# Two attention branches of eight heads share one PSUM bank, one eviction and one normalisation, and their exponents alternate in threes

## The chip, the cores and the metric

The kernel runs on all 8 cores of one Trainium2 chip. The input has 32 sequences of 256 tokens with 128 channels; each core computes 4 whole sequences (batches below) and no core talks to another. The metric is device microseconds (us) of the slowest core, the lower the better.

## The reference, cut to what matters

```python
xn = layernorm(x)
x = x + attn(xn) + ffn(xn)

def attn(x):                      # branch A: 16 heads of 8 channels
    q, k, v = heads(x @ Wq + bq), heads(x @ Wk + bk), heads(x @ Wv + bv)
    probs = softmax(where(causal_mask, -1e12, q @ k.T / 8 ** 0.5))
    return (probs @ v) @ Wm + bm

def ffn(x):                       # branch B: an attention, then experts
    x = x + attention(rmsnorm(x, w_ln1))
    return x + moe(rmsnorm(x, w_ln2))       # 8 experts, the best 2, and a shared one

def attention(x):                 # 16 heads; 32 plain channels and 32 rotated ones
    q = concat(q_nope, rope(q_rope)); k = concat(kv, rope(k_rope)); v = concat(kv, 0)
    return (softmax(where(mask, q @ k.T / 64 ** 0.5, -inf)) @ v) @ Wo
```

B's keys and values come from a latent of 16 channels, which all heads share. The kernel folds the matrices around it into the query and output weights, so B's probabilities are multiplied by the same 16 latent columns for every head.

## The kernel before, in words

`build` writes one program for five engines: PE (TensorE, matrix products), DVE (VectorE), ACT (ScalarE), POOL (GpSimd) and SP, which only issues DMAs. Each engine runs its instructions in written order and waits on semaphores. A DMA that ACT issues stands in ACT's own order; the profile shows the issuing as ACTq.

**Units.** The scores of a batch are cut into units, `UNITS` (L40): 128 keys by 128 queries by 8 heads. By the causal mask there are three for each half of the heads, so u = 0 to 2 for the first eight heads and 3 to 5 for the last eight, in each branch (`br` 0 is A, 1 is B). Units 0, 2, 3 and 5 also add the mask (`mask_pair`, four matrix products of identb and maskb). A's scores are eight products of qsA and ksA, B's six wider ones of qsB and ks. A unit's scores fill two PSUM banks.

**Every unit's scores are computed twice.** `max_pair` writes those of batch c+1 to `psm`, and DVE takes their maxima with a transposing reduction (L968). From them, through `join_max` and `max_row`, SP stores one row (A: cA into qsA, B: cB into qsB, L1742 and L1744) that subtracts the maximum inside the product. Then `exp_pair` writes those of batch c, with that row in, to `pse`, and ACT takes the exponent into one of four buffers PT (L1409).

**The loop.** c runs from -1 to 3 and k from 0 to 11; k is called a slot here, and the twelve slots of one c a pass. Slot k has exp_pair for unit k of batch c (k 0 to 5 are A's units, 6 to 11 B's) and max_pair for unit k of batch c+1. All other work is hung on slots by `if k == ...`: preparing batch c+2 (`prep_...`), the output of batch c, the tail and the experts of batches c-1 to c-3.

**The output of a batch** is made in four parts, each for one branch and eight heads. `pv_half` (L452) multiplies the exponents of three units by the values with a column of ones beside them, vA with 9 columns a head or vB with 17, as 24 products into the one bank `psv`, four heads side by side at partitions 32j. ACT's `evict` (L1420) copies the bank to OT; PE's `norm` (L478) turns it with four transposes; DVE's `norm` takes the reciprocal of the sums (L995) and multiplies (L1001). pv_half of the next part waits for the eviction of the one ahead.

**The copies.** `stack_a` copies the split queries and keys of A, 12 DMAs of 64 KB a batch, all on SP in the passes; `stack_b` copies B's queries, 6 DMAs of 256 KB: three on SP at k == 9, which wait for B's last exponent scores of the pass, and three on ACT at k == 0 of the next pass, right behind its first exponent.

**The end.** Behind the passes `moe_c`, the last pv_half, its eviction and turning, and the experts of the last two batches follow.

Of the kernel before, what the change touches and what calls it, by code (L numbers as in the profile page):

```python
# [9 lines left out]
F32 = mybir.dt.float32  # L10
# [6 lines left out]
H = 16  # L17
# [11 lines left out]
MAX_A = 62  # L29
# [27 lines left out]
def build(nc, I, out, NB):  # L57
    with ExitStack() as ctx:
# [19 lines left out]
        vA = [sb(f"vA{i}", [128, 2, H, 9]) for i in range(3)]  # L78
        vB = [sb(f"vB{i}", [128, 2, 17]) for i in range(3)]
# [19 lines left out]
        junk = sb("junk", [128, 2, 128])  # L99
# [10 lines left out]
        half = sb("half", [128, 16])  # L110
# [14 lines left out]
        rden = [sb(f"rden{i}", [128, 16]) for i in range(2)]  # L125
# [153 lines left out]
        def gp_ks(e, w, b):  # L279

            s = b % 2
            if b >= 2:
                w.wait_ge(s_ex, unit(1, b - 2, 5) + 1)
# [17 lines left out]
        SYNC_A = len(sync_a)  # L301

        def stack_a(e, w, b, copies, done):
# [5 lines left out]
            if b >= 2:  # L309
                w.wait_ge(s_ex, unit(0, b - 2, 5) + 1)  # L310
# [11 lines left out]
        def stack_b(e, w, b, copies, done):  # L322
# [3 lines left out]
            if b < 2:  # L326
                w.wait_ge(s_qz, b + 1)
            else:
                w.wait_ge(s_ex, unit(1, b - 2, 5) + 1)
# [46 lines left out]
        def _(e):  # L376
# [1499 lines left out]
```

## Time and profile before

| | us |
|---|---|
| median of 3 runs | 220.62 (220.45 to 220.81) |
| the profiled execution | 220.95 |
| its span (first to last instruction, slowest cores 3 and 6) | 219.1 |
| outside the span | 1.85 |
| spans of the cores | 216.0 to 219.1 |
| PE busy in the span | 183.0 (84%) |
| DVE busy | 158.9 (73%) |
| ACT busy | 95.6 (44%) |

The rows are of core 6, one of the two slowest. Pass -1 runs from about 24 to 53 us, pass 0 to 89, pass 1 to 127, pass 2 to 162, pass 3 to 191. "Idle" in a row is the time for which the engine stood still just before the instruction, and the name behind `<-` is what it then waited for. The granted clock is a share of 2.4 GHz: 0.5 is 1.2 GHz.

### The profile page before, as it was taken

How to read it: one execution, taken by the hardware profiler on the slowest of the kernel's cores; microseconds unless marked ns; L12 is line 12 of the kernel's file. 1: busy time of each engine (PE TensorE's matmuls, PEld its weight loads, DVE VectorE, ACT ScalarE, POOL GpSimd, SP SyncE). 2: the span in 40 equal slices, each digit the busy share in tenths (PEclk: the TensorE clock that was granted, in tenths of full speed). 3: DMA queues.
4: the chain of work that ended last, by engine and by line, in shares of the span. 5: the costliest groups of instructions: out<-in, count | busy, mean ns of one | idle time of the engine just before them, and what ended most of it. 6: DMA issues, size and time to landing. Idle time of an engine off the chain costs nothing.

```text
span 219.1 us, 5473 instructions; the slowest of 8 cores (216.0 to 219.1 us)
## 1 busy us (share of the span) xinstructions
PE 183.0 (84%) x2264; PEld 141.0 (64%) x2264; DVE 158.9 (73%) x368; ACT 95.6 (44%) x159; POOL 77.4 (35%) x94
## 2 busy tenths in 40 slices
PE   0548395967499999889999889999998999969974
PEld 0447374735388757668777567766776877658954
DVE  6699889695667885767889988568794136737693
ACT  3221224012246245476346435853555676635150
POOL 8479409189026079008146010230020230206200
PEclk9999769695559999999999999999999999999999
DMA  5975683200830310660320094000000000000000
GB/s 104 300 210 113 169 199 88 70 2 3 223 71 15 98 40 4 156 144 3 79 69 5 0 206 90 3 3 3 3 1 3 9 24 3 0 3 1 24 27 24
DMA packets 18457, 14.20 MB, mean 65 GB/s; under 512 B 6128, under 2 KB 14768, under 8 KB 18432
## 3 DMA queue, kind: packets, MB, share of 16 engines
q1 hardware_dynamic: 16576, 10.44, 19.4%
q10 hardware_dynamic: 1728, 3.15, 6.2%
q8 instruction: 18, 0.29, 0.5%
q0 software_dynamic: 128, 0.26, 0.5%
q14 instruction: 7, 0.06, 0.1%
HBM read 3.68 MB, written 0.52 MB: 19 GB/s over the span
## 4 chain that ended last, share of the span: by engine, by line
PE 59%; DVE 25%; ACT 7%; issue 4%; ACTq 2%; POOL 1%; DVEq 0%
PE ps L381 15%; PE pse L381 13%; PE psm L381 13%; PE psv L381 10%; DVE R L968 6%; ACT PT L1409 3%; PE ps L478 3%; ACTq L331 2%; ACT OT L1420 1%; DVE tc_ L939 1%; DVE rt L1055 1%; PE ps L556 1%; DVE rt L1087 1%; DVE th L1110 1%; DVE tc_ L267 1%
## 5 line engine op out<-in xcount | busy, mean ns | idle before, releaser
L968 DVE TRANSPOSE_TENSOR_REDUCE R<-psm 128x32 f32<-128x1024 f32 x42 | 52.3, 1246 | 19.4 <-PE psm L381 19.2
L1409 ACT ACTIVATE PT<-pse 128x1024 f32<-128x1024 f32 x42 | 43.0, 1024 | 32.5 <-PE pse L381 30.1
L381 PE MATMUL psm<-qsB,ks 63*128 63x512 f32 (+1 forms) x144 | 23.5, 433 | 2.4 <-DVE R L968 2.4
L381 PE MATMUL pse<-qsB,ks 64*128 64x512 f32 (+1 forms) x144 | 23.8, 437 | 0.0
L350 POOL TENSOR_TENSOR hT<-th,cbs 128x512 f32<-128x512 f32 x6 | 7.7, 1279 | 35.0 <-ACT cbs L1469 29.6
L381 PE MATMUL pse<-identb,maskb 64*128 64x256 bf16 x128 | 13.6, 295 | 6.0 <-ACT PT L1409 3.7
L1420 ACT ACTIVATE OT<-psv 128x512 f32<-128x512 f32 x16 | 9.6, 597 | 16.6 <-PE psv L381 16.6
L381 PEld LDWEIGHTS psm<-qsB,ks 63*128 63x128 f32 (+1 forms) x144 | 12.4, 190 | 5.3 <-DVE R L968 3.3
L381 PE MATMUL ps<-xs,wqx 128*128 128x256 f32 x72 | 12.5, 320 | 2.8 <-DVE wqx L1175 2.8
L381 PE MATMUL psm<-identb,maskb 64*128 64x256 bf16 x128 | 13.4, 291 | 1.6 <-DVE R L968 1.4
L381 PEld LDWEIGHTS pse<-qsB,ks 64*128 64x128 f32 (+1 forms) x144 | 12.1, 192 | 2.7 <-issue 0.6
L257 POOL TENSOR_TENSOR ts_<-ts_,pA 128x512 f32<-128x512 f32 x3 | 3.5, 1160 | 29.3 <-DVE pA L918 29.3
L381 PEld LDWEIGHTS ps<-xs,wqx 128*128 128x128 f32 x72 | 10.5, 215 | 4.6 <-DVE xs L911 3.0
L381 PE MATMUL psv<-PT,vA 128*9 128x128 f32 x384 | 12.3, 277 | 0.0
L381 PEld LDWEIGHTS pse<-identb,maskb 64*128 64x128 bf16 x128 | 3.7, 96 | 13.2 <-ACT PT L1409 6.3
L381 PE MATMUL psv<-PT,vB 128*17 128x128 f32 x384 | 12.0, 274 | 0.0
L381 PEld LDWEIGHTS psv<-PT,vB 128*17 128x17 f32 x384 | 9.8, 97 | 2.0 <-issue 1.7
L1381 ACT ACTIVATE pB<-tc_ 128x1024 fp32r<-128x1024 f32 x4 | 4.2, 1058 | 15.5 <-POOL tc_ L267 13.4
L381 PEld LDWEIGHTS psv<-PT,vA 128*9 128x9 f32 x384 | 9.8, 92 | 1.6 <-issue 0.7
L381 PE MATMUL psm<-qsA,ksA 62*128 62x128 bf16 (+1 forms) x192 | 10.7, 235 | 0.0
L1643 POOL TENSOR_TENSOR zz<-zz,yy 128x256 f32<-128x256 f32 x4 | 2.9, 729 | 21.3 <-DVE zz L1016 21.3
L381 PE MATMUL pse<-qsA,ksA 64*128 64x128 bf16 (+1 forms) x192 | 10.4, 233 | 0.0
(259 smaller groups left out, 420.2 us busy)
## 6 DMA issues: line engine op xcount, KB each, us to landing
qsB<-pB ACTq DMA_DIRECT2D x12, 256.0 KB, 5.2
qsB<-pB SPq DMA_DIRECT2D x12, 256.0 KB, 4.3
qsA<-pA SPq DMA_DIRECT2D x22, 64.0 KB, 2.1
ksA<-pA SPq DMA_DIRECT2D x22, 64.0 KB, 2.0
tables<-in_tables SPq DMA_DIRECT2D x1, 640.0 KB, 9.2
hT<-in_folds SPq DMA_DIRECT2D x1, 576.0 KB, 7.4
xs<-in_x SPq DMA_DIRECT2D x2, 256.0 KB, 6.2
out<-zz SPq DMA_DIRECT2D x4, 128.0 KB, 1.9
```

The lines of the kernel that those rows point to most:

```text
L257: e.tensor_tensor(rA[:], fA[:], pA[:, 0], ALU.subtract).then_inc(s_ra, 1)
L267: e.tensor_tensor(tc_[:, :, a], tc_[:, :, a], ts_[:, :, a], ALU.add).then_inc(s_tr, 1)
L331: e.dma_start(qsB[s][64 * i + k:64 * i + 64:ROWS_B].bitcast(F32), pB[:, k, i].bitcast(F32)).then_inc(done, 16)
L350: e.tensor_tensor(hT[:, s % 2, 2 * h:2 * h + 2, :], th[h][:].rearrange("p (f t) -> p f t", f=2), cbs[h][:].rearrange("p (f t) -> p f t", f=2),
L381: return e.matmul(o, l, r, start=start, stop=stop, skip_group_check=True)
L478: t = e.transpose(bk[:, c:c + 128], OT[n % 2][:, 256 * a + 128 * qt:256 * a + 128 * qt + 128], ident)
L556: t = e.transpose(bk[:, c:c + 128], BT[:, qt, 128 * a:128 * a + 128], ident)
L968: e.tensor_reduce(red, max_bank(b, u)[:].rearrange("p i (c q) -> p (i c) q", q=32), AX.X, ALU.max, apply_transpose=True).then_inc(s_mr, 1)
L1381: e.activation(pB_hi[:, 2:6], rot, ACT.Copy).then_inc(s_pb1, 1)
L1409: e.activation(PT[g % 4], exp_bank(b, u)[:], ACT.Exp, scale=(8.0 ** -0.5, 0.125)[br]).then_inc(s_pt, 1)
L1420: e.activation(OT[n % 2][:], PV[:], ACT.Copy).then_inc(s_ot, 1)
L1643: step(e.tensor_tensor(z, z, y, ALU.add))
```

## The change

**One bank for both branches.** The two parts of the same eight heads go to one bank. vA gets 26 columns for the first 128 keys (A's 8 values, a one, 17 zeros) and 9 for the others; vB gets 26 (9 zeros, 16 latent columns, a one). `pv_part` of A starts the bank, that of B adds to it without a wait for an eviction. So there are two evictions, two turnings and two reciprocals a batch in place of four; the two multiplications of each `norm` in DVE are L1001's two kinds, as before. `prep_v` writes its values in two instructions.

**The order of the exponents** becomes A 0-2, B 0-2, A 3-5, B 3-5 (`placed`, `order`). Since B's first unit is now in slot 3, its row is needed there and not in slot 6. The order of the maxima stays.

**The table.** Each piece has its own half slot h = 0 to 23 (slot k is h = 2k and 2k+1) in place of a slot with a fixed side. `LEAD` is 0: the two counters of the new loops run together.

**The copies.** stack_b is issued by SP alone (h = 22), ahead of B's row; of stack_a's 12 DMAs four go to ACT in passes 0 and 1 (h = 18 and 19), eight stay on SP. stack_a of batch c+2 waits for A's last exponent scores of the pass, which are now in slot 8 and not in slot 5.

```diff
-        vA = [sb(f"vA{i}", [128, 2, H, 9]) for i in range(3)]
-        vB = [sb(f"vB{i}", [128, 2, 17]) for i in range(3)]
+        vA = [[sb(f"vA{i}{k}", [128, H, n]) for k, n in ((0, 26), (1, 9))] for i in range(2)]
+        vB = [sb(f"vB{i}", [128, 2, 26]) for i in range(2)]
...
+        P_X, P_PV3, P_PV0, P_NM0, P_ROPE0, P_JOIN0, P_KK, P_NM1, P_JOIN1, P_TIN, P_QK = 1, 1, 6, 17, 12, 13, 14, 5, 3, 6, 6
...
+        S_SA, S_ROW0, S_SB, S_ROW1, S_LX, S_ST = 11, 13, 22, 22, 5, 22
...
+        def placed(br, b, u):
+
+            return 12 * b + 6 * (u // 3) + 3 * br + u % 3
+
+        def order(k):
+
+            return k // 3 % 2, 3 * (k // 6) + k % 3
...
+        act_a = copies_a[8:]
...
-                w.wait_ge(s_ex, unit(0, b - 2, 5) + 1)
+                w.wait_ge(s_ex, placed(0, b - 2, 5) + 1)
...
-            def pv_half(br, b, hh):
-
-                n = 4 * b + 2 * br + hh
+            def pv_part(br, b, hh):
+
+                n = 4 * b + 2 * hh + br
                 w.wait_ge(s_pt, 3 * n + 3)
                 released(w, ("v", "k2")[br], b)
                 w.wait_ge(s_sa, 2)
-                if n:
-                    w.wait_ge(s_ot, n)
+                if br == 0 and n:
+                    w.wait_ge(s_ot, n // 2)
...
-                        v = vA[b % 3][:, kt, h0 + i, :] if br == 0 else vB[b % 3][:, kt, :]
+                        v = vA[b % 2][kt][:, h0 + i, :] if br == 0 else vB[b % 2][:, kt, :]
                         c = 256 * a + 128 * qt
-                        t = mm(PV[32 * j:32 * j + (9, 17)[br], c:c + 128], v,
-                               PT[unit(br, b, u) % 4][:, a, 128 * j:128 * j + 128], u == 3 * hh and a == 0, True)
+                        t = mm(PV[32 * j:32 * j + (26 if br or kt == 0 else 9), c:c + 128], v,
+                               PT[placed(br, b, u) % 4][:, a, 128 * j:128 * j + 128], br == 0 and u == 3 * hh and a == 0, True)
...
-                e.tensor_reduce(vA[b % 3][:, :, :, 0:8], v, AX.X, ALU.add).then_inc(f, 1)
+                for k in range(2):
+                    t = e.tensor_reduce(vA[b % 2][k][:, :, 0:8], v[:, k], AX.X, ALU.add)
+                t.then_inc(f, 1)
...
-                dst = (AT, BT)[br][:].rearrange("p q (h r) -> p q h r", r=d)[:, :, 8 * hh:8 * hh + 8, :]
-                e.tensor_tensor(dst, v[:, :, :, 0:d], bl(rd, d), ALU.mult).then_inc(f, 1)
+                own = slice(8 * hh, 8 * hh + 8)
+                e.tensor_tensor(BT[:].rearrange("p q (h r) -> p q h r", r=16)[:, :, own, :], v[:, :, :, 9:25], bl(rd[:, :, :, 1], 16), ALU.mult)
+                e.tensor_tensor(AT[:].rearrange("p q (h r) -> p q h r", r=8)[:, :, own, :], v[:, :, :, 0:8], bl(rd[:, :, :, 0], 8), ALU.mult).then_inc(f, 1)
...
-            def evict(br, b, hh):
-
-                n = 4 * b + 2 * br + hh
-                w.wait_ge(s_pv, n + 1)
+            def evict(b, hh):
+
+                n = 2 * b + hh
+                w.wait_ge(s_pv, 2 * n + 2)
...
+                if c >= 0 and soon and h == A_SA:
+                    stack_a(e, w, n2, act_a[0:2], d_ar[n2 % 2])
+                if c >= 0 and soon and h == A_SA + 1:
+                    stack_a(e, w, n2, act_a[2:4], d_ar[n2 % 2])
...
+            for t in range(-12, 12 * NB - LEAD):
+                (c, k), (cb, kb) = divmod(t, 12), divmod(t + LEAD, 12)
+                front(c, 2 * k)
+                back(cb, 2 * kb)
+                if cb >= 0:
+                    exp_unit(order(kb)[0], cb, order(kb)[1])
+                front(c, 2 * k + 1)
+                back(cb, 2 * kb + 1)
```

**PE at the start of pass 1, from the last part of batch 0 to slot 3.** `psv` is the output bank, `qsA1` and `qsB1` are exponent scores of A and B, the line with `R01` is the turning of B's maxima, `OT1` the turning of an output part, `BT` and `AT` that of the tail. Before:

```order
L381 MATMUL psv<-PT,vB0 17x128 x24
L381 MATMUL pse<-qsA1,ksA1 128x128 x8
L381 MATMUL psm<-qsA0,ksA0 128x128 x8
L468 MATMUL ps2<-first,R01 128x128
L478 MATMUL ps0<-first,OT1 128x128 x4
L381 MATMUL pse<-identb,maskb 128x4x64 x4
L381 MATMUL pse<-qsA1,ksA1 128x128 x8
L381 MATMUL psm<-identb,maskb 128x4x64 x4
L381 MATMUL psm<-qsA0,ksA0 128x128 x8
L556 MATMUL ps1<-first,BT 128x128 x4
L560 MATMUL ps2<-first,AT 128x128 x2
```

and now:

```order
L492 MATMUL ps0<-first,R01 128x128
L405 MATMUL pse<-identb,maskb 128x4x64 x4
L405 MATMUL pse<-qsA1,ksA1 128x128 x8
L405 MATMUL psm<-identb,maskb 128x4x64 x4
L405 MATMUL psm<-qsA0,ksA0 128x128 x8
L502 MATMUL ps2<-first,OT1 128x128 x4
L405 MATMUL ps1<-xs2,wqk 128x256 x6
L405 MATMUL psv<-PT,vA10 26x128 x16
L405 MATMUL psv<-PT,vA11 9x128 x8
L580 MATMUL ps0<-first,BT 128x128 x4
L584 MATMUL ps2<-first,AT 128x128 x2
L405 MATMUL pse<-identb,maskb 128x4x64 x4
```

The turning of the output moved behind slot 2's pair, the first output part of the batch moved up from slot 4 to ahead of slot 3, and the last line opens slot 3, which is B's first exponent unit now.

**ACT from the first exponent of pass 0.** `PT` is an exponent, `xs2` the preparing of batch 2, `qsB1` a copy of stack_b, `ts_` the queries and keys of A, `OT0` an eviction. Before:

```order
L1409 ACTIVATE PT<-pse 128x1024
L1355 ACTIVATE xs2<-ps0 128x512
L331 DMA qsB1<-pB 16x8x512 x3
L1409 ACTIVATE PT<-pse 128x1024 x2
L1368 ACTIVATE ts_<-ps2,first 128x256
```

and now:

```order
L1405 ACTIVATE PT<-pse 128x1024
L1351 ACTIVATE xs2<-ps0 128x512
L1405 ACTIVATE PT<-pse 128x1024 x2
L1364 ACTIVATE ts_<-ps1,first 128x256
```

The three copies no longer stand ahead of the second exponent.

**SP at the end of pass 0.** `cA` and `cB` are the rows of maxima. Before:

```order
L1742 DMA qsA1<-cA 1x64x32 x4
L331 DMA qsB0<-pB 16x8x512 x3
L1744 DMA qsB1<-cB 1x64x64 x2
```

and now:

```order
L1735 DMA qsA1<-cA 1x64x32 x4
L351 DMA qsB0<-pB 16x8x512 x6
L1737 DMA qsB1<-cB 1x64x64 x2
```

Six copies stand ahead of B's row where three did.

## Rows read from the trace of the kernel before

**Rows 1.** The chain of work that ended last, by engine, of the profile page.
```profile
PE 59%; DVE 25%; ACT 7%; issue 4%; ACTq 2%; POOL 1%; DVEq 0%
```

**Rows 2.** Spans and mean granted TensorE clock of two cores.
```profile
core 4: 216.3 us, clock 0.961
core 6: 219.1 us, clock 0.938
```

**Rows 3.** Stretches: length, busy of PE, PEld, DVE, ACT, POOL, clock, DMA share, GB/s.
```profile
24.00:53.00 29.00, 21.21 (x155) 15.32 (x157) 24.82 (x44) 5.65 (x12) 15.34 (x20) 0.75 0.37 92
53.00:66.80 13.80, 11.01 (x147) 8.36 (x143) 7.95 (x17) 5.62 (x8) 3.63 (x4) 0.54 0.50 118
66.80:192.80 126.00, 119.18 (x1712) 89.86 (x1709) 91.51 (x207) 70.02 (x108) 34.86 (x39) 1.00 0.18 42
```

**Rows 4.** Groups by line: tile, shape, count, busy us, mean ns, idle before.
```profile
L381 PEld LDWEIGHTS psv<-PT,vB 128*17 128x17 f32 x384 | 9.8, 97 | 2.0 <-issue 1.7
L381 PEld LDWEIGHTS psv<-PT,vA 128*9 128x9 f32 x384 | 9.8, 92 | 1.6 <-issue 0.7
L1420 ACT ACTIVATE OT<-psv 128x512 f32<-128x512 f32 x16 | 9.6, 597 | 16.6 <-PE psv L381 16.6
L478 PE MATMUL ps<-first,OT 128*128 128x128 f32 x60 | 9.3, 278 | 0.8 <-ACT OT L1420 0.8
L995 DVE RECIPROCAL rden<-ps 128x16 f32<-128x16 f32 x15 | 3.6, 240 | 5.1 <-PE ps L478 4.9
L1001 DVE TENSOR_TENSOR AT<-ps,rden 128x128 f32<-128x128 f32 x8 | 2.3, 292 | 0.3
```

**Rows 5.** Timeline of PE, pass 1: start, duration, what, idle before.
```profile
95.01 0.39 PE L381 MATMUL pse<-identb,maskb 64*128 64x256 bf16 x4 [0.20 <-ACT PT L1409]
97.51 0.39 PE L381 MATMUL pse<-identb,maskb 64*128 64x256 bf16 x4
...
100.30 1.50 PE L381 MATMUL psv<-PT,vA 128*9 128x128 f32 x48
101.73 0.40 PE L381 MATMUL pse<-qsA,ksA 64*128 64x128 bf16 x8
...
113.46 0.60 PE L478 MATMUL ps<-first,OT 128*128 128x128 f32 x4
113.99 0.39 PE L381 MATMUL pse<-identb,maskb 64*128 64x256 bf16 x4
...
118.51 1.50 PE L381 MATMUL psv<-PT,vB 128*17 128x128 f32 x48
119.94 0.98 PE L381 MATMUL pse<-qsB,ks 64*128 64x512 f32 x6
122.00 0.98 PE L381 MATMUL psm<-qsB,ks 63*128 63x512 f32 x6 [1.08 <-DVE R L968]
```

**Rows 6.** Timelines of PE, ACT and DVE at the start of pass 0.
```profile
59.66 0.61 PE L381 MATMUL pse<-identb,maskb 64*128 64x256 bf16 x4 [2.79 <-ACT PT L1409]
63.06 0.61 PE L381 MATMUL pse<-identb,maskb 64*128 64x256 bf16 x4
...
55.60 2.94 ACTq L331 DMA_DIRECT2D qsB<-pB  x3
58.58 1.02 ACT L1409 ACTIVATE PT<-pse 128x1024 f32<-128x1024 f32 x1 [2.45 <-issue]
...
56.84 1.24 DVE L968 TRANSPOSE_TENSOR_REDUCE R<-psm 128x32 f32<-128x1024 f32 x1
58.51 0.19 DVE L986 TENSOR_TENSOR cB<-negm,cB 128x32 fp32r<-128x32 f32 x1
```

**Rows 7.** B's row of maxima by tile: issues with min/median/max ns, then their landing.
```profile
L1744 SPq DMA_DIRECT2D qsB<-cB x8: 463/547/907, 58.7 to 169.4; - x8
DMA to landing us min/median/max: 2.1/2.3/4.5
```

**Rows 8.** Timeline of PE behind the passes.
```profile
192.82 0.38 PE L609 MATMUL ps<-first,rt 128*16 128x128 f32 x2 [1.66 <-DVE rt L1103]
```

More of the change, by code:

```diff
@@ L808, in _ @@
+            now = 12 * NB - LEAD
             moe_c(LAST - 1)
@@ L1134, in moe_early, with back @@
+            def back(c, h):
+                b0, b1, b2, b3 = 0 <= c < NB, 1 <= c <= NB - 1, 2 <= c <= NB - 1, 3 <= c <= NB - 1
+                if b0 and h == V_NM0:
+                    norm(c, 0)
+                if b1 and h == V_NM1:
+                    norm(c - 1, 1)
+                if b1 and h == V_TAIL:
+                    tail(c - 1)
+                if b1 and h == V_EMS:
                     moe_ms(c - 1)
-                if s1 and k == K_XLO:
+                if b1 and h == V_EXLO:
@@ L1317, in _ @@
+            for t in range(-12, 12 * NB - LEAD):
+                (c, k), (cb, kb) = divmod(t, 12), divmod(t + LEAD, 12)
+                front(c, 2 * k)
+                back(cb, 2 * kb)
+                if c < NB - 1 and t >= -10:
+                    max_unit(k // 6, c + 1, k % 6)
+                front(c, 2 * k + 1)
+                back(cb, 2 * kb + 1)
             moe_hu(LAST - 1, 0)
-            norm(1, LAST, 1)
+            norm(LAST, 1)
             moe_hg(LAST - 1, 2)
@@ L1487, in moe_early, with back @@
+            def back(c, h):
+                b0, b1, b2 = 0 <= c < NB, 1 <= c <= NB - 1, 2 <= c <= NB - 1
+                if b1 and h == A_EV1:
+                    evict(c - 1, 1)
+                if b1 and h == A_SQ:
+                    moe_sq(c - 1)
+                if b0 and h == A_EV0:
+                    evict(c, 0)
+                if b1 and h == A_TAIL:
+                    tail(c - 1)
+                if b1 and h == A_EYTC:
                     moe_yt(c - 1)
-                if s1 and k == K_X:
+                if b1 and h == A_EX:
@@ L1575, in _ @@
+            for t in range(-12, 12 * NB - LEAD):
+                (c, k), (cb, kb) = divmod(t, 12), divmod(t + LEAD, 12)
+                front(c, 2 * k)
+                back(cb, 2 * kb)
+                if cb >= 0:
+                    exp_unit(order(kb)[0], cb, order(kb)[1])
+                front(c, 2 * k + 1)
+                back(cb, 2 * kb + 1)
             moe_c(LAST - 1)
-            evict(1, LAST, 1)
+            evict(LAST, 1)
             moe_th(LAST - 1, 2)
@@ L1715, in _ @@
+            for t in range(-12, 12 * NB - LEAD):
+                (c, k), (cb, kb) = divmod(t, 12), divmod(t + LEAD, 12)
+                for i in range(2):
+                    front(c, 2 * k + i)
+                    back(cb, 2 * kb + i)
             moe_h(e, w, LAST - 2, 1, s_h)
```

616 lines of the change are left out of this document (267 added, 349 removed).

## The prediction

> **What bounds the kernel now.** I read the chain of waits first: 59% of it lies on PE and 25% on DVE [rows 1], so PE's work counts, but not everywhere. The table of stretches says where [rows 3]. Over 24 to 53 us DVE is busy 24.82 of 29.00 us and PE 21.21: DVE bounds pass -1. Over 53 to 66.8 us neither is full and the granted clock is 0.54, mostly the lower level of 1.2 GHz. Over 66.8 to 192.8 us PE is busy 119.18 of 126.00 us at full clock, DVE 91.51, ACT 70.02: here a PE instruction that is gone is worth nearly its whole time, and only 6.82 us are idle. Last come the places where PE stood still: 2.79 us at 59.66, behind an exponent that itself waited 2.45 us for ACT's issuing of three copies [rows 6]; 1.08 us at 122.00 behind a reduction of DVE [rows 5]; 1.66 us at 192.82 behind the routing [rows 8].
>
> **1. Half the turnings go.** A turning of four transposes takes PE from 113.46 to 113.99, 0.53 us from its start to the next one's [rows 5]; their printed times overlap, so the 278 ns mean is not the price [rows 4]. There are 16 before and 8 after, and all eight that go (two in each of passes 0 to 3) lie in the PE-bound stretch: 8 x 0.53 = 4.2 us less.
>
> **2. Half the evictions and reciprocals go.** That is 8 x 0.60 us on ACT and 8 x 0.24 us on DVE [rows 4]. Both engines have idle time in the stretch, so I count 0. What they can still give is a shorter wait somewhere: PE's idle 6.82 us bounds it above. The split of the values' reduction adds an instruction to DVE four times, at most one reciprocal's 0.24 us each: 1.0 us, hidden likewise; its cover is DVE's 34 us of idle time there, and uncovered it costs that 1.0.
>
> **3. The products of exponents and values** keep their number. A part with 9 columns takes PE from 100.30 to 101.73, one with 17 from 118.51 to 119.94: 1.43 us both [rows 5]. No row shows 26 columns. The weight load grows by 5 ns for 8 columns [rows 4]; carried on, 256 loads of A by 17 more columns (11 ns) and 384 of B by 9 more (6 ns) would be 2.8 + 2.3 = 5.1 us if none of it were hidden. The range is 0 to +5.1, and I take 0, since from 9 to 17 the part did not lengthen. The Trainium skill's page "TensorE: Matmul & The Clock Gate", in its section on what each phase is for, says that a weight load's time scales with the column count and that loads are pulled ahead of running products. The first half speaks against the change, and the loads' own rows agree with it; by the first half alone the sum would be the 5.1 us worse, by both together it stays.
>
> **4. ACT's three copies at the start of pass 0 go to SP.** The second exponent no longer waits its 2.45 us. PE then goes on with slot 2's exponent scores at about 57.2 in place of 59.66. The maxima scores of that slot need the reduction that ends at 56.84 + 1.24 = 58.08 [rows 6], which is later than those exponent scores need but ahead of their end, so DVE takes over as the limit with little idle left: 2.4 us less. In passes 1 and 2 the same copies stood on ACT but PE was busy beside them: 0. The four copies of A that ACT issues now stand at slots 9 and 10 of passes 0 and 1, 8 issues; three issues took 2.94 us at their worst [rows 6], so two in a row are 1.0 to 2.0 us, behind a PE that has a pair and an output part to do meanwhile. I take 0, with +2 as the other end.
>
> **5. B's row is needed three slots earlier.** Its path: reduction 1.24, from there to the end of the row's arithmetic 58.70 - 58.08 = 0.62 [rows 6], first issue 0.2 later, second issue 0.55 behind it, landing 2.3 [rows 7]: 4.9 us from the end of slot 1. PE's cover in passes 1 and 2: from 95.01 to 97.51, 2.50 us, a pair, the tail's six transposes and the query and key products [rows 5], then a turning 0.53 and an output part 1.43: 4.5 us, plus the 0.2 to 0.5 that PE waits for the exponent there. So 0 to 0.4 us each. In pass 0 there is no tail and no turning, but the half clock stretches the rest: 59.66 to 63.06 is 3.40 [rows 6], with an output part of at least 1.43, 4.8 or more; there the landing was 4.5 [rows 7], so the row's path is 7.1 less the 0.9 us for which PE waits first anyway: up to 1.7 us. Six copies now stand ahead of the row on SP, at about 0.6 us each 3.7 us in all, which ends ahead of DVE's row. For the three passes together I take +0.7, of 0 to +2.5. A's row is needed in slot 0 as before but leaves SP after slot 8's copies: 0 to +0.4 in pass 0, in the same range.
>
> **6. Pass -1.** The reduction of the values leaves the middle of the pass and the row of A's maxima comes earlier. DVE bounds this pass, so up to one reduction and its wait, 1.5 us, can go; I take -0.5.
>
> **7. The end.** The routing's last steps stand at h = 20, ahead of the experts' product at h = 21 that they followed before, and the norms are fewer: the wait of 1.66 us [rows 8] should go. The last norm does B and A, +0.29 us [rows 4], before the tail's transposes. Together -1.4.
>
> **8. Lost cover.** Work taken from PE lets the ping-pong of scores, exponent and reduction show. PE's idle share in the stretch is 5.4% [rows 3]. I give back a quarter of step 1, +1.0; the ends are 0 and all 4.2.
>
> **The sum**, against the profiled execution of 220.95 (span 219.1 and 1.85 around it; the median of the runs, 220.62, is 0.3 lower, inside what I can tell): 220.95 - 4.2 - 2.4 + 0.7 - 0.5 - 1.4 + 1.0 = 214.15. I say 214.1.
>
> **Rivals.** (a) **The cover was all.** PE goes from a row of work to a row of waits on DVE's reductions, as at 122.00: step 8 is 4.2 and not 1.0. For it speaks that each slot holds a reduction of 1.24 us and an exponent of 1.02; against it, that DVE and ACT are idle 34 and 56 us of the 126. It gives 217.4. (b) **B's row holds slot 3 in every pass**, the mechanism that ends slower. The place is the first exponent scores of B in slot 3. If the six copies still move when the row is issued, its landing is not 2.3 but 4.5 or, as with 1.5 MB ahead of it, 2 us more: the path becomes 7.1 to 9.1 us against covers of 4.5 to 4.8, so 2.3 to 4.6 us in each of three passes, 7 to 14 in all in place of 0.7. It turns the sign from 7.5 us on, a wait of 2.5 a pass; its middle gives 214.1 - 0.7 + 9.5 = 222.9. Against it: in passes 1 and 2 the row landed in 2.3 with the same bytes sent shortly before, and DVE makes it no earlier now. The Trainium skill's page "DMA: Bandwidth & Descriptors", in the section on queues, rings and completion order, says that a DMA's semaphore write lands only after all earlier writes of that DMA engine, whatever the queue; by that rule moving three copies from ACT's queue to SP's changes nothing for the row. (c) **The weight loads show**: 214.1 + 5.1 = 219.2. (d) **The clock.** Core 6 has a mean clock of 0.938 and 219.1 us, core 4 0.961 and 216.3 [rows 2]. Without the stall at 57 to 59.66 the slow cores may get full clock earlier: 2.8 us less, 211.3. (e) **The moved work costs what it saves**: with the ends of steps 4, 5 and 8 the sum is 214.1 + 2 + 1.8 + 3.2 = 221.1, level within the bound below.
>
> **How the numbers follow.** Forecast 214.1: 0.56. (a) 0.16, (b) 0.07, (c) 0.03, (d) 0.13, (e) 0.05. The forecast's own range is 212 to 216. With (d) below and (a) above, the range is 210.5 to 218.5: it leaves out (b), (c), (e) and a little of each side, about 0.18. A change of 0.2%, 0.44 us, is about the least that a measurement of this kernel can tell from none. Faster by more: the forecast, (a), (c), (d), 0.88; within: 0.03, half of (e) and more; slower by more: (b) and the rest of (e), 0.09.
>
> **What the changed profile would show.** Right: four transposes eight times; PE's start-to-start of an output part still 1.43 us in both branches; no ACTq row between the first two exponents of pass 0 and no idle of 2.79 us on PE there; no wait over 0.5 us at B's first exponent in passes 1 and 2; moe_c without a wait; PE busy in the stretch of passes 0 to 3 still above 92%. Wrong: a wait on a DMA, the row of cB, at slot 3 in each pass (b); output parts of 1.6 us or more (c); the same span of the passes with more idle on PE before psm's scores (a).

## The result, and the profile of the changed kernel

The changed kernel takes **224.92 us** (median; 220.72 for the kernel before in the same runs), ratio 1.019 with a 95% interval of 1.0169 to 1.021. The forecast was 214.1, faster, with a range of 210.5 to 218.5: it is 10.8 us off and on the wrong side. Some runs of a kernel fall into a slower state of the chip with a lower clock; every ratio here is of the other runs alone, while the medians take in all, so the two can differ, as in e6. The profiled execution took 224.45 us, its span is 222.6 on core 6, and 1.85 us lie around it as before. The rows below are of core 6 again.

The page's chain by engine, which answers to [rows 1], then the spans of the two cores of [rows 2]:

```profile
PE 55%; DVE 22%; ACT 6%; DMA 4%; issue 4%; POOL 4%; SPq 2%; DVEq 0%; POOLq 0%
```

```profile
core 4: 220.2 us, clock 0.946
core 6: 222.6 us, clock 0.921
```

DMA and SP's issuing are new in the chain, 6% together, and both cores have a lower granted clock than before (0.961 and 0.938). The stretches of [rows 3], and four shorter ones (the same columns):

```profile
24.00:53.00 29.00, 20.62 (x153) 15.34 (x153) 23.46 (x43) 4.92 (x12) 14.48 (x19) 0.71 0.42 93
53.00:66.80 13.80, 7.41 (x133) 5.34 (x131) 9.13 (x19) 5.13 (x7) 5.64 (x6) 0.92 0.58 119
66.80:192.80 126.00, 118.54 (x1692) 88.65 (x1692) 88.90 (x201) 65.50 (x101) 32.34 (x35) 0.97 0.19 42
62.00:70.00 8.00, 3.06 (x32) 1.67 (x24) 0.54 (x3) 1.02 (x1) 1.82 (x2) 0.67 0.38 69
...
120.00:126.00 6.00, 3.33 (x61) 2.19 (x61) 5.62 (x17) 2.14 (x3) 2.36 (x1) 1.00 0.32 71
126.00:130.00 4.00, 4.00 (x26) 2.94 (x26) 1.96 (x4) 1.35 (x2) 0.66 (x2) 0.57 0.00 0
...
215.00:222.60 7.60, 4.80 (x18) 4.06 (x18) 1.91 (x5) 0.00 (x0) 0.00 (x0) 0.50 0.06 17
```

At 62 to 70 us PE is busy 3.06 of 8.00 us. At 120 to 126 it is busy 3.33 of 6.00 while DVE is busy 5.62, and right behind that the clock is 0.57. The last 7.6 us run at 1.2 GHz. Two places stand out in PE's timeline:

```profile
62.11 0.39 PE L405 MATMUL pse<-identb,maskb 64*128 64x256 bf16 x4
67.20 1.65 PE L405 MATMUL pse<-qsB,ks 64*128 64x512 f32 x6 [4.70 <-DMA qsB<-cB]
...
121.36 0.98 PE L405 MATMUL pse<-qsB,ks 64*128 64x512 f32 x6
125.01 0.98 PE L405 MATMUL psm<-qsB,ks 63*128 63x512 f32 x6 [2.67 <-DVE R L980]
```

The first is B's row of maxima in slot 3 of pass 0, the second DVE's reduction in slot 9 of pass 1. Neither is a matter of core 6 alone: in the same execution all eight cores wait for the row in slot 3 of pass 0, 1.16 to 4.70 us (none does in the kernel before), and all eight wait 2.67 us for the reduction. What became of the groups of [rows 4]:

```profile
L1416 ACT ACTIVATE OT<-psv 128x512 f32<-128x512 f32 x8 | 4.8, 597 | 10.8 <-PE psv L405 10.8
L502 PE MATMUL ps<-first,OT 128*128 128x128 f32 x28 | 4.6, 287 | 0.0
L1005 DVE RECIPROCAL rden<-ps 128x32 f32<-128x32 f32 x7 | 2.4, 337 | 0.8 <-PE ps L502 0.8
```

Seven of the eight turnings write `ps`, the last one `psm`. So the change does what it says: half the turnings, evictions and reciprocals are there. It is the rest that lost the time.

**Where it was lost.** The starts of ACT's exponents are milestones that both kernels share; the last column is the best version found below (e10).

| core 6, us | before | changed | e10 |
|---|---|---|---|
| first exponent of pass 0 | 53.6 | 55.2 | 51.4 |
| exponent of slot 3, pass 0 | 65.3 | 68.9 | 61.9 |
| first of pass 1 | 89.7 | 92.5 | 84.7 |
| first of pass 2 | 127.7 | 132.4 | 120.4 |
| first of pass 3 | 163.3 | 167.2 | 156.1 |
| last exponent | 190.3 | 193.2 | 182.5 |
| end of the span | 219.1 | 222.6 | 209.7 |

On core 6 the changed kernel loses 1.6 us in pass -1 and 2.0 more by slot 3 of pass 0; it wins 0.8 in the rest of that pass, loses 1.8 in pass 1, and wins 0.8 in pass 2 and 0.9 in pass 3. Core 6 of the kernel before was late itself at the first exponent. The mean over the eight cores is 52.6 us before, 55.1 changed and 52.3 in e10, so pass -1 costs 2.5 us there. By the same means slot 3 of pass 0 costs 1.7 more and pass 1 2.0, while pass 2 wins 0.8, pass 3 1.0 and the end 1.2.

### The profile page after: what moved, and what is told of

Same layout as the page of the kernel before. It is cut to its first block, busy times and chain, and to the rows that moved or that the text cites. A ratio compares the mean times of both kernels' runs of the same rounds, so it can differ in the third digit from the quotient of the medians.

```text
span 222.6 us, 5406 instructions; the slowest of 8 cores (218.6 to 222.6 us)
## 1 busy us (share of the span) xinstructions
PE 182.1 (82%) x2232; PEld 140.2 (63%) x2232; DVE 156.9 (70%) x364; ACT 91.2 (41%) x151; POOL 77.9 (35%) x98
## 4 chain that ended last, share of the span: by engine, by line
PE 55%; DVE 22%; ACT 6%; DMA 4%; issue 4%; POOL 4%; SPq 2%; DVEq 0%; POOLq 0%
PE ps L405 15%; PE pse L405 14%; PE psm L405 12%; PE psv L405 10%; DVE R L980 7%; ACT PT L1405 3%; DMA qsB<-cB 3%; SPq L351 2%; DMA xs<-in_x 2%; DVE tc_ L949 1%; ACT OT L1416 1%; POOL pB L291 1%; PE ps L502 1%; DVE rt L1090 1%; PE ps L580 1%
## 5 line engine op out<-in xcount | busy, mean ns | idle before, releaser
L405 PE MATMUL pse<-qsB,ks 64*128 64x512 f32 (+1 forms) x138 | 25.0, 472 | 4.9 <-DMA qsB<-cB 4.7
L405 PE MATMUL ps<-xs,wqx 128*128 128x256 f32 x72 | 13.6, 341 | 2.8 <-DVE wqx L1227 2.8
L405 PEld LDWEIGHTS ps<-xs,wqx 128*128 128x128 f32 x72 | 11.5, 236 | 4.8 <-DVE xs L921 3.0
L405 PE MATMUL psv<-PT,vA 128*26 128x128 f32 (+1 forms) x384 | 12.1, 274 | 0.3 <-ACT PT L1405 0.3
L405 PE MATMUL psv<-PT,vB 128*26 128x128 f32 x384 | 12.1, 274 | 0.0
L405 PEld LDWEIGHTS psv<-PT,vA 128*26 128x26 f32 (+1 forms) x384 | 9.8, 100 | 2.6 <-issue 1.5
L286 POOL TENSOR_TENSOR tc_<-tc_,ts_ 128x512 f32<-128x512 f32 x6 | 7.7, 1276 | 8.3 <-DVE ts_ L951 8.3
L405 PEld LDWEIGHTS psv<-PT,vB 128*26 128x26 f32 x384 | 9.9, 105 | 1.0 <-issue 0.2
L405 PE MATMUL psm<-qsA,ksA 62*128 62x128 bf16 (+1 forms) x184 | 9.8, 229 | 0.8 <-DVE R L980 0.8
L980 DVE TRANSPOSE_TENSOR_REDUCE R<-pse 128x32 f32<-128x1024 f32 x6 | 7.4, 1239 | 3.8 <-PE pse L405 3.8
```

Source lines behind the costliest of these rows:

```text
L286: e.tensor_tensor(tc_[:, :, a], tc_[:, :, a], ts_[:, :, a], ALU.add).then_inc(s_tr, 1)
L405: return e.matmul(o, l, r, start=start, stop=stop, skip_group_check=True)
L980: e.tensor_reduce(red, max_bank(br, b, u)[:].rearrange("p i (c q) -> p (i c) q", q=32), AX.X, ALU.max, apply_transpose=True).then_inc(s_mr, 1)
```

## The experiments

Each time is a median, each ratio is to the kernel before in the same runs.

**Pass -1 (e4).** In `front` of PE's loop:

```diff
-                if soon and h == P_X:
+                if soon and h == (3 if c < 0 else P_X):
```

> Changed kernel, but in pass -1 alone the preparing products of batch 1 (prep_x on PE) stand behind the maxima scores of slot 1 again, as before the change. Theory 1: DVE's idle time of 2.90 us at 28.8 us came from them, and the pass ends 1 to 2 us sooner; if B's row is made sooner by as much, the time falls by 1 to 1.6 us, to 223.3 to 223.9. Theory 2: the pass is bounded elsewhere, or what it wins is taken up by PE's wait on B's row: within 0.4 us of 224.9.

Measured: 222.74 us, ratio 1.0146 (1.0059 to 1.0233), 2.2 less than the changed kernel. DVE's timeline in pass -1, first of the changed kernel, then of e4:

```profile
25.49 0.42 DVE L296 TENSOR_TENSOR kt_<-kt_ 128x256 f32<-128x256 f32 x1
28.81 1.25 DVE L980 TRANSPOSE_TENSOR_REDUCE R<-pse 128x32 f32<-128x1024 f32 x1 [2.90 <-PE pse L405]
```

```profile
25.50 0.43 DVE L296 TENSOR_TENSOR kt_<-kt_ 128x256 f32<-128x256 f32 x1
25.85 1.24 DVE L980 TRANSPOSE_TENSOR_REDUCE R<-pse 128x32 f32<-128x1024 f32 x1
```

In pass -1 the new table put `prep_x` and the eight products of `setup_wvo` ahead of slot 1's maxima scores, and DVE, which bounds this pass, stood still for 2.90 us. With them in the old order the first exponent comes at 52.7 in place of 55.2. The gain is a little over the theory's, although PE still waits 3.47 us for B's row: the two add up. The ratio's interval overlaps that of the changed kernel, so the time alone would not show it; the first exponents do. Their mean over the eight cores is 55.1 us in the changed kernel and 54.6 to 55.5 in the six other runs with its pass -1 (e1, e2, e3, e8, e11, e12); it is 52.1 to 52.6 in the five with e4's edit.

**B's row, by its place in the queue (e1).**

```diff
+                if n1 < NB and h == S_ROW1:
+                    max_row(1, n1)
                 if soon and h == S_SB:
                     stack_b(e, w, n2, sync_b + act_b, d_br[n2 % 2])
-                if n1 < NB and h == S_ROW1:
-                    max_row(1, n1)
```

> Changed kernel, but SP issues B's row of maxima ahead of the six stack_b copies in every pass. Theory 1 (traffic): the row is late in slot 3 of pass 0 because it stands behind 1.5 MB of copies; with the row first it lands within 2.5 us of its issue, PE's wait of 4.70 us there falls under 1 us, and part of the half clock behind it goes too: 219.0 to 221.0 us in place of 224.9. The copies then land later, at about 70 us, and B's first maxima scores of slot 6 may wait up to 2 us. Theory 2 (the row is made late by DVE and PE, the copies are beside the point): the wait stays above 2.5 us and the time within 1 us of 224.9.

Measured: 228.75 us, ratio 1.0394 (1.033 to 1.0458): slower still, a miss of both theories on the time, though the first one's mechanism is there. The DMAs, first of the changed kernel (issued in 55 to 70 us), then of e1 (55 to 75): what, engine, count, size, median us to landing.

```profile
qsB<-pB SPq DMA_DIRECT2D x6, 256.0 KB, 4.8
qsB<-cB SPq DMA_DIRECT2D x2, 16.0 KB, 6.0
```

```profile
qsB<-pB SPq DMA_DIRECT2D x6, 256.0 KB, 5.6
qsB<-cB SPq DMA_DIRECT2D x2, 16.0 KB, 2.2
```

The row's landing falls from 6.0 to 2.2 us and PE's wait at slot 3 is gone. The row was late by the 1.5 MB under way when it was issued; the same bytes behind it do it no harm. But the copies end later, and another engine waits for that. ACT and PE in e1:

```profile
71.22 0.60 ACT L1372 ACTIVATE pB<-ps 128x512 fp32r<-128x512 f32 x1 [3.48 <-DMA qsB<-pB]
```

```profile
72.79 0.61 PE L405 MATMUL pse<-identb,maskb 64*128 64x256 bf16 x4 [2.43 <-ACT PT L1405]
```

ACT prepares batch c+2 into pB, which the copies must have read first; it stands in front of the next exponent. The same comes back in pass 1 (3.28 us on ACT, 2.31 on PE at 110.98). So the copies have two deadlines, the row's landing and the reuse of their source.

**B's row, by the queue that issues the copies (e2).**

```diff
+                if c >= 0 and n1 < NB and h == 1:
+                    stack_b(e, w, n1, act_b, d_br[n1 % 2])
...
-                    stack_b(e, w, n2, sync_b + act_b, d_br[n2 % 2])
+                    stack_b(e, w, n2, sync_b, d_br[n2 % 2])
```

(the first pair in ACT's `front`, the second in SP's)

> Changed kernel, but three of the six stack_b copies go back to ACT behind the first exponent of a pass, as before the change; all other orders stay. The bytes are the same, SP's queue is shorter by three issues. Theory 1 (traffic, whichever queue issues): B's row still waits for 1.5 MB, PE's wait at slot 3 of pass 0 stays 3 to 5 us, and ACT's issuing adds up to 2.5 us at the second exponent of pass 0, partly under the same wait: 224.5 to 227. Theory 2 (three more issues ahead of it on SP's own queue make the row late): the wait falls under 2 us and the time to 221.5 to 223.

Measured: 223.09 us, ratio 1.0141 (1.0077 to 1.0205). On core 6 PE doesn't wait for the row at all; cores 0, 2 and 5 wait 1.44, 0.34 and 1.30 us. Both theories were half right. The row's longest landing is 4.5 us, and in front of it PE waits 2.33 us for the exponent that ACT's issuing holds up, which hides what is left.

The bytes are the same, and the issuing is hardly shorter: SP is through with its three at 57.73 and ACT at 59.51, 3.65 us behind the first start, where SP alone takes 3.81. What differs is the rate at which the bytes move (last column, GB/s). First the changed kernel, then e2:

```profile
60.00:62.00 2.00, 2.00 (x54) 1.75 (x53) 1.92 (x7) 0.84 (x2) 0.00 (x0) 1.00 1.05 215
62.00:64.00 2.00, 0.51 (x12) 0.12 (x4) 0.31 (x2) 0.00 (x0) 1.55 (x2) 1.00 1.08 203
```

```profile
60.00:62.00 2.00, 1.36 (x19) 1.11 (x21) 1.07 (x7) 0.87 (x2) 0.00 (x0) 0.66 1.08 324
62.00:64.00 2.00, 2.00 (x16) 1.60 (x12) 1.25 (x1) 0.74 (x1) 0.00 (x0) 0.50 0.71 121
```

With all six copies on SP's queue the core moves 203 to 215 GB/s there, with three on each of two queues 324, and is nearly done by 63.5 us. In half-microsecond steps, the rate is above 100 GB/s for 7.0 to 7.5 us on each of the eight cores of the changed kernel and for 5.5 to 6.0 on those of e2.

**Fewer bytes ahead of the row, in a gap of ACT (e5).** e4's edit, and e2's with `h == 5`, behind the third exponent.

> Changed kernel with the edit of e4_pass_minus_1 (preparing products of batch 1 behind the maxima scores of slot 1 in pass -1), and three of the six stack_b copies issued by ACT behind its third exponent of a pass, so that only 768 KB stand ahead of B's row and ACT's issuing lies in a gap of its own. Theory (the row is late by the bytes that are under way when it is issued): PE's wait at slot 3 of pass 0 falls from 3.5 to 4.2 us to under 1 us, and the time by 3 us against e4's 222.7, to 219 to 220.5. Rival (the bytes only move, and the copies of ACT now hold ACT's preparing of pB, which must wait until they have read it): a wait of 1 to 2.5 us on ACT between slots 4 and 6 of passes 0 and 1 takes its place, 221.5 to 223.

Measured: 219.75 us, ratio 0.997 (0.9926 to 1.0014), 3.0 less than e4. The row is in time in pass 0. What the rival foresaw came in small: in pass 2 ACT's copies fall together with the row, and PE waits 1.53 us for it at 135.15.

**The routing ahead of slot 9's maxima (e3, e11, e9).** DVE's timeline of the changed kernel in pass 1, with POOL's at the same time:

```profile
117.11 1.25 DVE L980 TRANSPOSE_TENSOR_REDUCE R<-psm 128x32 f32<-128x1024 f32 x1
...
119.76 0.35 DVE L1005 RECIPROCAL rden<-ps 128x32 f32<-128x32 f32 x1
120.14 0.42 DVE L1011 TENSOR_TENSOR BT<-ps,rden 128x256 f32<-128x256 f32 x1
120.48 0.28 DVE L1012 TENSOR_TENSOR AT<-ps,rden 128x128 f32<-128x128 f32 x1
120.68 0.16 DVE L1082 TENSOR_REDUCE rs<-rt 128x2 f32<-128x16 f32 x1
...
121.49 2.09 DVE L1090 TENSOR_TENSOR rt<-rt,rs 128x16 f32<-128x16 f32 x1
123.62 0.17 DVE L1092 TENSOR_TENSOR rt<-rt 128x16 f32<-128x16 f32 x1
123.71 1.24 DVE L980 TRANSPOSE_TENSOR_REDUCE R<-psm 128x32 f32<-128x1024 f32 x1
```

```profile
121.19 2.36 POOL L291 TENSOR_TENSOR pB<-tc_,pB 128x1024 fp32r<-128x1024 f32 x1 [3.07 <-ACT pB L1377]
```

Between the end of one reduction that PE waits for and the start of the next lie 5.35 us of other work. (The routing's second part, L1061 to L1077, is not shown; it is in this gap both before and now.) Before the change the routing's third part (here L1082 to L1092, 3.1 us with the long step) stood behind the second of these reductions, and B's normalisation (here the merged one, three rows, 1.05 us) behind the third. DVE in the kernel before, in the same pass:

```profile
117.82 2.13 DVE L1055 TENSOR_TENSOR rt<-rt,rs 128x16 f32<-128x16 f32 x1
...
120.70 1.24 DVE L968 TRANSPOSE_TENSOR_REDUCE R<-psm 128x32 f32<-128x1024 f32 x1
121.86 0.13 DVE L1071 TENSOR_REDUCE rs<-rt 128x2 f32<-128x16 f32 x1
...
123.02 1.25 DVE L968 TRANSPOSE_TENSOR_REDUCE R<-psm 128x32 f32<-128x1024 f32 x1
...
124.44 0.42 DVE L1001 TENSOR_TENSOR BT<-ps,rden 128x256 f32<-128x256 f32 x1
```

First only the third part was put back:

```diff
-        ... V_EROUTE1, V_EXS, V_EROUTE3 = 7, 11, 12, 14, 13, 15, 7, 16, 17, 11, 18
+        ... V_EROUTE1, V_EXS, V_EROUTE3 = 7, 11, 12, 14, 13, 15, 7, 16, 17, 11, 19
```

> Changed kernel, but the third part of the routing on DVE stands behind the maxima of slot 9 again and not ahead of them. Theory 1: the wait of 2.67 us for DVE at 125 us in pass 1 is routing and normalisation of slot 9 in front of one reduction; the routing steps there take 3.0 us with their hiccup of 2.09 us, so the wait falls under 1 us and the time by 1.2 to 2.2 us, to 222.7 to 223.7. Theory 2 (DVE's work is only put off): the next reduction is late by as much, or the hiccup comes ahead of another one, and the time stays within 0.4 us of 224.9.

Measured: 223.03 us, ratio 1.0129 (1.0077 to 1.0182). The wait of 2.67 us is gone at its place and comes back as 2.28 us before the next maxima scores, at 127.44: as to the wait, theory 2. The last exponent on core 6 starts 0.4 us sooner only, and its first one had already started 0.9 sooner in this execution; the rest of the 1.9 us of the median can't be traced to the routing. Then the third and the later parts were moved back by one and a half slots, in passes 1 and 2:

```diff
-                if b1 and h == V_EROUTE3:
+                if b1 and h == (21 if c < NB - 1 else V_EROUTE3):
...
-                if b1 and h == V_EROUTE4:
+                if b1 and h == (23 if c < NB - 1 else V_EROUTE4):
```

> Changed kernel, and only the second half of the routing moved as in e9. Theory: the same wait of 2.67 us and the half clock behind it go: 3 to 4.5 us less than 224.9, 220.4 to 221.9. Rival: 223.5 or more.

> Kernel of e5_pass_and_act_copies, and the second half of the routing on DVE (15 small steps) moved in passes 1 and 2 from around the maxima of slot 9 to around those of slot 11. Theory (the routing, the merged normalisation and a small step of 2.08 us ahead of the maxima of slot 9 hold PE for 2.67 us in pass 1, and the half clock behind that idle costs 2 us more): the wait falls under 1 us, the granted clock stays at 1.00 behind it, and the time falls by 3 to 4.5 us from 219.75 to 215.3 to 216.8. Rival (the work is only put off, as in e3): another wait over 2 us and the half clock behind it come in slots 10 or 11: above 218.5.

Measured: alone 221.18 us, ratio 1.0059 (1.0022 to 1.0096), 3.7 less than the changed kernel; on top of e5 214.71 us, ratio 0.977 (0.9697 to 0.9842), 5.0 less than e5 and more than expected. Two stretches of e5, then two of e11 (the columns of [rows 3]):

```profile
114.00:118.00 4.00, 1.33 (x8) 0.83 (x6) 3.79 (x10) 1.02 (x1) 1.45 (x1) 0.75 0.12 22
118.00:122.00 4.00, 4.00 (x24) 2.57 (x22) 1.95 (x3) 0.61 (x2) 0.00 (x0) 0.50 0.00 0
```

```profile
120.00:126.00 6.00, 6.00 (x92) 4.29 (x90) 4.55 (x14) 3.69 (x6) 2.41 (x2) 1.00 0.36 81
126.00:130.00 4.00, 4.00 (x76) 3.29 (x76) 3.79 (x14) 2.01 (x2) 1.53 (x3) 1.00 0.73 168
```

In e5 PE stands still for 2.67 us in the first stretch, and all of the second runs at 1.2 GHz: 24 products in 4.00 us, where e11 gets through 76 of its own, partly shorter ones. The wait is paid twice, once standing and once at half clock; so taking away 2.67 us can give more than 2.67. By the mean over the eight cores pass 1 gets 4.6 us shorter in e11 and 4.4 in e9, and pass 2, where the moved steps now stand elsewhere too, 1.2 and 0.9 longer. How far the 5.0 of e9 is above the 3.7 of e11 by more than chance is not shown: by the mean spans of the eight cores of one execution each the two gains are 3.4 and 2.8.

**POOL's long instruction (e12).** In `gp_rlo` one instruction became two of half the size:

```diff
-            e.tensor_tensor(pB_lo[:, 2:6], rot, pB_hi[:, 2:6].bitcast(F32), ALU.subtract).then_inc(s_pb2, 1)
+            for i in (2, 4):
+                t = e.tensor_tensor(pB_lo[:, i:i + 2], rot[:, i - 2:i], pB_hi[:, i:i + 2].bitcast(F32), ALU.subtract)
+            t.then_inc(s_pb2, 1)
```

> Changed kernel, but POOL's subtraction into pB (128x1024, 2.36 us) is issued as two instructions of half the size. Theory (a small tensor_tensor of DVE that starts while POOL's instruction runs ends only with it): DVE's longest small step at 121 us in pass 1 takes at most 1.2 us and not 2.09, perhaps with a second one stretched behind it; the wait of 2.67 us falls by 0.9 us or stays if the second one is stretched too: 223.5 to 225. Rival (the stretching has nothing to do with POOL's instruction): the step still takes 2.1 us.

Measured: 225.26 us, ratio 1.0248 (1.0184 to 1.0312). POOL, then DVE:

```profile
123.00 2.50 POOL L292 TENSOR_TENSOR pB<-tc_,pB 128x512 fp32r<-128x512 f32 x2 [3.08 <-ACT pB L1379]
```

```profile
123.10 0.17 DVE L1090 TENSOR_REDUCE rs<-rt 128x2 f32<-128x16 f32 x1
123.31 1.00 DVE L1092 TENSOR_TENSOR rt<-rt,rs 128x16 f32<-128x16 f32 x1
124.34 1.19 DVE L1094 TENSOR_TENSOR rt<-rt 128x16 f32<-128x16 f32 x1
125.45 1.24 DVE L982 TRANSPOSE_TENSOR_REDUCE R<-psm 128x32 f32<-128x1024 f32 x1
```

The time is 0.3 above the expected range. As to the steps the theory held in both its halves: the first small step is stretched to 1.00 us, until about the middle of POOL's pair, and the next one to 1.19, until its end. Splitting gains nothing, as the second instruction catches the next step.

**The prediction's single terms (e6, e7, e8).** e6 is the kernel before with `sync_b + act_b` in SP's call of `stack_b` and without ACT's call. e7 is the kernel before with 26 columns, and nothing else:

```diff
-                        t = mm(PV[32 * j:32 * j + (9, 17)[br], c:c + 128], v,
+                        t = mm(PV[32 * j:32 * j + (26 if br or kt == 0 else 9), c:c + 128], v,
```

(`v` is then 26 neighbouring columns of the same tiles). e8 is the changed kernel with

```diff
-                for qt in range(2):
+                for qt in (0, 1, 0, 1):
```

in PE's `norm`.

> Kernel before, and only this: all six stack_b copies are issued by SP in slot 9, none by ACT (step 4 of the prediction alone). Theory 1 (the prediction's step 4): PE's wait of 2.79 us at 59.66 us goes and 2.4 us with it: 218.0 to 218.6 in place of 220.6. Theory 2: the wait goes, but the half clock or the maxima behind it keep the time, or the row lands later than slot 6 can hide: within 0.5 us of 220.6.

> Kernel before, and only this: the products of exponents and values take 26 columns for A's first 128 keys and for B, as in the changed kernel, in place of 9 and 17; the surplus columns are neighbouring values whose results nobody reads. Theory 1 (step 3 as predicted): an output part still takes PE 1.43 us from start to start and the time stays within 0.4 us of 220.6. Theory 2 (weight loads show): up to 5.1 us more, 223 to 225.7.

> Changed kernel, but each of its eight turnings issues its four transposes twice, 32 transposes more, as many as the change took away. Theory 1 (step 1 of the prediction): a turning costs PE 0.53 us and all of it shows where PE bounds: 3 to 4.2 us more, 227.9 to 229.1 in place of 224.9. Theory 2 (lost cover was all of it, PE waits for others anyway in the changed kernel): under 1.5 us more.

Measured: e6 218.14 us, ratio 0.9866 (0.975 to 0.9983), by its median 2.2 less than the kernel before beside it (220.34), and 2.9 by the ratio. The row's longest landing there is 5.7 us, against 4.5 in the kernel before with the same bytes on two queues; slot 6, where that kernel needs the row, hides it. e7 220.37, ratio 1.0015 (0.9963 to 1.0066); its load rows grow to 105 and 108 ns and an output part still takes PE 1.44 us (115.92 to 117.36). e8 227.13, ratio 1.0318 (1.0243 to 1.0393), 2.2 more than the changed kernel, under theory 1's 3 to 4.2 and over theory 2's 1.5. By the two ratios (1.0318 and 1.019) it is 2.8.

**Everything mended (e10), its turnings doubled (e13), and the kernel before mended (e14).** e10 is e9 with ACT's copies in pass 0 alone and `A_EV1` 3 in place of 2, which puts the eviction behind the second exponent. e14 is e6 with K_ROUTE3's and K_ROUTE4's calls at slot 11 in passes 1 and 2.

> Kernel of e9_e5_and_routing_later, but ACT issues copies in pass 0 alone (in passes 1 and 2 all six stand on SP as in the changed kernel), and the eviction at the start of a pass stands behind the second exponent and not ahead of it. Theory: the wait of 1.53 us on B's row in pass 2 of e5 and half of each of the waits of 0.82 us behind that exponent go: 1.5 to 2.5 us less than e9. Rival: B's row then is late in pass 1, or the eviction is late for the turning: no gain.

> Kernel of e10_all_mended, but each of the eight turnings issues its four transposes twice. Theory 1 (a turning costs PE its 0.53 us, and in e8 the waits of the changed kernel covered part): 3.5 to 4.2 us more than 213.8, 217.3 to 218.0. Theory 2 (a turning costs less than that, since the transposes fill idle time of PE while it waits for exponents and maxima): 2 to 2.8 us more, as in e8, 215.8 to 216.6.

> Kernel before with six stack_b copies on SP (as in e6) and the second half of the routing on DVE moved behind the maxima of slot 11 in passes 1 and 2. Theory 1: the kernel before loses its wait of 1.08 us at slot 10 of pass 1 and half of that at the same place of pass 2, 1 to 2 us less than 218.1, 216 to 217, and sharing the bank is worth the rest to e10's 213.8, 2 to 3 us. Theory 2: the routing is harmless there, the time stays within 0.5 us of 218.1, and e10 is ahead by 4 us.

Measured: e10 **213.82 us**, ratio 0.9722 (0.9661 to 0.9782), 0.9 less than e9 where 1.5 to 2.5 were expected; the wait of 1.53 us on the row is gone, and one of the waits of 0.82 us is 0.64 now. e13 217.16, ratio 0.9849 (0.9782 to 0.9917): 3.3 more, 0.42 a turning, between the theories; by the ratios 2.8, 0.35 a turning. PE's timelines, e13 with eight transposes, then the changed kernel with four:

```profile
74.18 1.09 PE L502 MATMUL ps<-first,OT 128*128 128x128 f32 x8
75.21 0.39 PE L405 MATMUL pse<-identb,maskb 64*128 64x256 bf16 x4
```

```profile
82.97 0.66 PE L502 MATMUL ps<-first,OT 128*128 128x128 f32 x4
83.56 0.39 PE L405 MATMUL pse<-identb,maskb 64*128 64x256 bf16 x4
```

Four more transposes lengthen the stay from 0.59 to 1.03 us, 0.44. That prices four transposes more in a turning, not a turning that is gone: the 0.15 us that the stay has beside them is not in it.

e14 217.93, ratio 0.9885 (0.9828 to 0.9942), level with e6. It did not take away the wait that it aimed at, and it brought another:

```profile
117.53 0.98 PE L381 MATMUL psm<-qsB,ks 63*128 63x512 f32 x6 [1.09 <-DVE R L968]
```

The 1.09 us are the 1.08 of [rows 5]: what stands ahead of that reduction is the routing's second part, which e14 leaves there, and at 126.77 PE now waits 1.25 us behind the moved steps. So e14 doesn't tell whether the routing does harm in the old order, and it is not mended as e10 is. e10 is 4.1 us ahead of it by the medians and 3.6 by the ratios.

## Why the prediction was wrong, step by step

The medians go down by 2.2 us (e4, pass -1), 3.0 (e5, the row), 5.0 (e9, the routing) and 0.9 (e10), to 213.8. Each of these kernels builds on the one ahead of it, so that the four add up is no check; what shows the three stalls as causes is that each edit takes away its own wait. The forecast of 214.1 came near e10's time partly by luck: e10 has edits that the prediction did not have, and the terms do not match one by one. The steps in their order:

**1, the turnings.** Right in kind; the size is bounded from below only. Four transposes cost 0.35 to 0.44 us by e13 and its rows, and a whole turning takes 0.59 in the changed kernel's row where 0.53 was read before. So the eight that went are worth 2.8 us at the least, and the 4.2 stays neither shown nor refuted. e8's 2.2 to 2.8 in the changed kernel can't be told from e13's 2.8 to 3.3.

**2, evictions and reciprocals hidden.** This is the costliest failure by the medians. "Both engines have idle time in the stretch" is an average over 126 us. The merged normalisation of 1.05 us and the routing's third part were moved ahead of slot 9's reduction, and the prediction priced neither move; it priced the split reduction of the values and the instructions that went, and looked at what the change adds to DVE and not at what stands in front of each reduction now. One wait of 2.67 us followed, with half clock behind it: 3.7 us by the medians (e11), 5.0 once the others were gone (e9).

**3, 26 columns.** Right: nothing (e7), with the part at 1.44 us. The loads grew as carried on and all of it stayed hidden.

**4, ACT's copies.** Right for ACT: 2.4 foretold, 2.2 to 2.9 measured alone (e6). In the changed kernel the second exponent indeed follows the first at once (56.7 after 55.2), and the gain was lost two slots on.

**5, B's row.** The failed sentence is "there the landing was 4.5": it was kept for a row that stands behind six copies on one queue. The step counted SP's issuing of 3.7 us and found that it ends in time, which it nearly does (60.00, the row at 60.05, its arithmetic done at 59.77); it did not count that their bytes then still need until about 65. The 4.5 was measured with the copies on two queues; with all six on one, e6 has 5.7. The landing was 6.2 and the wait 4.70, where up to 1.7 was allowed (the step's own terms, 7.1 less 0.9 against 4.8, give 1.4). Rival (b) had this mechanism and its price (2.3 to 4.6 a pass), but in all passes (the middle of its 7 to 14 us would have given 223.9 and not 222.9); it came in pass 0, on all eight cores, and else only as 0.50 us in pass 1 on core 4, since in passes 1 and 2 the copies start 6.9 and 7.4 us ahead of the row and not 3.9. The Trainium skill's page "DMA: Bandwidth & Descriptors" (queues, rings and completion order) was cited there: a DMA's semaphore write lands after all earlier writes of that DMA engine, whatever the queue. By that rule bytes ahead of the row delay it and bytes behind it don't, and e1 agrees (2.2 in place of 6.0 us). The inference that moving three copies to SP's queue changes nothing for the row was ours, and wrong: with six copies on one queue the bytes moved at 203 to 215 GB/s, with three on each of two at up to 324 (e2), and the row landed after 5.7 us and not 4.5 (e6 against the kernel before). Why one queue moves them slower is not shown.

**6, pass -1.** Wrong in sign: 0.5 less foretold, 1.6 more measured on core 6 (2.5 by the mean of the cores) and 2.2 won back by e4. Even with e4's edit the first exponent comes at 52.1 to 52.6 us by the mean, and at 52.3 to 52.6 in the four runs of the kernel before and its variants, so the foretold gain is not there. "The reduction of the values leaves the middle of the pass" was read off DVE's order alone; PE's new order held DVE up for 2.90 us.

**7, the end.** The wait at `moe_c` is gone and the end is shorter: from the last exponent to the end of the span core 6 takes 28.8 us before and 27.2 in e10, both at 1.00: 1.6, against 1.4 foretold. By the mean of the eight cores it is 29.1 before, 28.0 in the changed kernel and 28.1 in e10. On core 6 of the changed kernel half clock over the last 7.6 us took it back (29.4).

**8, lost cover.** 1.0 us was guessed for a general thinning. No general thinning showed: PE is busy 118.54 of the 126 us, 94% where above 92% was foretold, though from 66.80 on only, behind the wait of 4.70 us. The loss came in one place, the one that rival (a) named ("as at 122.00"), by instructions moved, not by cover lost.

**Rival (d)** had the clock on the wrong side: the stalls were moved, not removed, and the mean clock of core 6 fell from 0.938 to 0.921. Where the stall of pass 0 really went, the clock rose: 0.968 in e6 and 0.967 in e10.

Together, steps 1, 7 and 8 said 4.6 us for sharing the bank; e10 against e14 gives 3.6 to 4.1. That this is near is no proof of the steps. By the means of the eight cores e10 takes 2.2 us less in pass 1, where e14 has its two waits for DVE, 0.4 and 0.6 less in passes 2 and 3, and 1.3 less at the end; the two differ in the order of the exponents as well. What the bank alone is worth stays open.

## What to carry to other kernels

When a change reorders a table, price the order and not only the instructions: for each instruction that another engine waits for, list what now stands between it and the one before it, on the engine that makes it and on the one that feeds it. A small transfer was as late here as the bytes that were under way when it was issued, and those moved slower from one queue than from two; look at when those end, not when their issuing ends, and remember that putting them behind it delays whoever waits to overwrite their source. An idle gap on PE can be worth more than its length: half clock followed the one of 2.67 us here.

## What the runs showed of the hardware

A 128x16 tensor_tensor of DVE with both inputs in SBUF takes 0.17 us in these timelines, and took 2.09 us when it started inside POOL's 2.36 us instruction; it ended when that ended (121.49 + 2.09 = 123.58 against 121.19 + 2.36 = 123.55). A reduction of the same tile ran beside it in 0.17 us (L1088 at 121.29), and in e3 a transposing reduction from PSUM started 0.51 us ahead of POOL's instruction (121.35) and took its usual 1.24 us. The row of 2.13 us at 117.82 in the profile before ends at 119.95, and POOL's instruction there at 119.92. The Trainium skill's page "SBUF — State Buffer", section "SBUF: two separate sides", says that DVE and GpSimd share a pair of ports as an exclusive lock for the whole instruction, which a DVE operation with two SBUF inputs needs against a GpSimd operation that reads SBUF; these rows and e12's agree with it.

Bytes and queues: six copies of 256 KB issued by SP alone moved at 203 to 215 GB/s (changed kernel, 60 to 64 us), three by SP and three by ACT at up to 324 GB/s (e2).

Idle time of PE and its clock: in e5, PE was busy 1.33 of 4.00 us and then ran the next 4.00 us wholly at 1.2 GHz (granted clock 0.50). In the kernel before, a wait of 1.08 us in pass 1 left the clock at 1.00.
